# First row scores from three DMA queues, and a state-space model's decays as running sums on VectorE

### What is the reference?

```python
x = x + attention(layernorm(x))         # 16 heads of 16, softmax over 1024 keys
x = x + mixture(layernorm(x))           # 8 experts, top 1, and a shared one
x = x + state_space(layernorm(x))
x = x + mixture(layernorm(x))

def state_space(u):
    z, xBC, dt = split(u @ W_in.T)
    dt = softplus(dt + dt_bias)
    xBC = silu(causal_conv4(xBC) + b_conv)      # x, B, C
    A_dt = -exp(A_log) * dt
    # L[i, j] = exp(sum of A_dt over j < d <= i) for j <= i, else 0
    # Y = (C B^T * L) (x dt) within a chunk, plus what the state of the chunks before gives
    g = (Y + x * D) * silu(z)
    return g * rsqrt(mean(g * g) + 1e-5) * norm_w @ W_out.T
```

### What does the change do?

In the prologue the first stack's key parts are issued as soon as each of the three parts is there, the high query parts by GpSimd, the other query parts by ScalarE. The row scores go through the first key half for all units, then through the second. The last value projection and the two projections of the second quad are cut into parts that lie between row scores, the values are copied out by ScalarE in place of VectorE, and the maxima are turned after nine of the twelve early units.

For batches 1 to 3 the rates are transposed once, stored to DRAM, and loaded back into EM, broadcast over the partitions. VectorE makes the sums there in place, with a scan that adds and then multiplies by a triangle of zeros and ones. Two scans follow each of the first four tiles' taps, and the statistics of the batch before follow the second tile's. GpSimd applies its norm. Batch 0 keeps its matmuls. The order of ScalarE's work in batches 1 to 3 stays.

```diff
             load_x(0)
-            load_stacks(0, 1)
+            first_stacks()
+            def first_stacks():          # SyncE
+                for half in range(2):
+                    cols = slice(half * HALF, (half + 1) * HALF)
+                    for part, ready in ((0, hi_done), (1, mid_done), (2, split_done)):
+                        sp.wait_ge(ready, half + 1)
+                        for r in range(PARTS):
+                            if K_PART[r] == part:
+                                sp.dma_start(KS[HD * r:HD * r + HD, 0, :, cols], HML[P // 2:P, part, cols]).then_inc(stack_ready[0] if half else first_keys, 16)
+                for r in range(PARTS):
+                    sp.dma_start(QS[HD * r:HD * r + HD, 0, 1, :, :].rearrange("d m t -> d (m t)"),
+                                 HML[0:P // 2, Q_PART[r], HALF:2 * HALF]).then_inc(late_queries[0], 16)
...
             act.wait_ge(qk_ready, 2)
             high_part(0, None, 1, 6)
+            act.wait_ge(split_done, 1)
+            for r in range(PARTS):
+                if Q_PART[r] > 0:
+                    act.dma_start(QS[HD * r:HD * r + HD, 0, 0, :, :].rearrange("d m t -> d (m t)"),
+                                  HML[0:P // 2, Q_PART[r], 0:HALF]).then_inc(first_keys, 16)
+            for g in range(4):
+                act.wait_ge(v_ready, g + 1)
+                act.activation(VS[:, 2 * g:2 * g + 2, :], ps[:, g % 3, :].rearrange("p (t c) -> p t c", t=2), ACT.Copy).then_inc(tr0_out, 1)
...
-            for g in range(4):
-                project_v(0, g, 3 if g == 3 else 0, g % 3)
-            for half in range(2):
-                project_qk(0, 1, half, 1 + half, 7 - half)
-            pe.wait_ge(stack_ready[0], 16 * STACK_DMAS)
-            pe.wait_ge(first_keys, 16 * PARTS)
-            for n in range(MAX_UNITS):
-                row_scores(0, n)
+            for g in range(3):
+                project_v(0, g, 0, g)
+            pe.wait_ge(first_keys, 16 * (PARTS + 3))
+            pe.wait_ge(first_queries, 16 * 3)
+            for at, n in enumerate(BY_KEY_HALVES):
+                if at == MAX_UNITS // 2:
+                    pe.wait_ge(stack_ready[0], 16 * STACK_DMAS)
+                row_scores(0, n, at)
+                if at in PROJECT_AFTER:
+                    job, part = divmod(PROJECT_AFTER.index(at), 2)
+                    if job == 0:
+                        if part == 0:
+                            pe.wait_ge(tr0_out, PAIRS + 1)
+                        project_v(0, 3, 0, 0, range(part, part + 1))
+                    else:
+                        project_qk(0, 1, job - 1, job, 8 - job, range(part, part + 1))
             pe.wait_ge(late_queries[0], 16 * PARTS)
             pe.wait_ge(ident_bf_ready, 1)
-            transpose_maxima(0, FIRST_MAX_USE)
             for n in range(EARLY_UNITS):
                 row_scores(1, n)
+                if n == TURNED_AFTER:
+                    transpose_maxima(0, FIRST_MAX_USE)
...
                     for c in range(TB):
-                        decay(b, c)
                         last_transposes(b - 1, c)
...
+                def sum_rates(b, c):         # VectorE
+                    dve.tensor_tensor_scan(EM[:, c, :], EM[:, c, :], RA[:, 0, :, :].rearrange("p h c -> p (h c)"), 0.0,
+                                           ALU.add, ALU.mult).then_inc(em_ready, 1)
...
-                with dve.Fori(1, NB) as b:
+                for b in range(1, NB):
                     for ct in range(CT_TILES):
-                        if ct == CT_TILES - 1:
+                        taps_of(b, ct)
+                        if ct == 1:
                             dve.wait_ge(o_added, b * TB + 2)
-                        taps_of(b, ct)
-                    last_statistics(b - 1)
+                            last_statistics(b - 1)
+                            dve.wait_ge(ln_stat, 2 * NT + b * TB)
+                            last_moments()
+                        if ct == 0:
+                            dve.wait_ge(rate_rows, b * (16 * TB) + 16)
+                        if ct < CT_TILES - 1:
+                            sum_rates(b, 2 * ct)
+                            sum_rates(b, 2 * ct + 1)
                     stage(b)
-                    dve.wait_ge(ln_stat, 2 * NT + b * TB)
-                    decay_rows(b, 0)
-                    last_moments()
-                    decay_rows(b, 1)
-                    for c in range(TB):
-                        last_normalize(b - 1, c)
-                        if c + 2 < TB:
-                            decay_rows(b, c + 2)
                     mix_batch(b, b - 1)
...
+                def normalize_last(b):       # GpSimd
+                    pool.wait_ge(tr_ready, 2 * NT + b * TB + 2)
+                    for i in range(TB):
+                        pool.tensor_scalar(XN3[:, i, :], X[:, b * TB + i, :], MV[:, i, 0:1],
+                                           RS3[:, i:i + 1], ALU.subtract, ALU.mult).then_inc(xn_ready, 1)
```

More of the change, by code:

```diff
@@ L168, in shared_bank_uses @@
     return sorted(uses, key=lambda use: use[0])
-FIRST_MAX_USE, FIRST_USES = 8, 9
+FIRST_MAX_USE, FIRST_USES = 4, 5
+BY_KEY_HALVES = [2 * i for i in range(MAX_UNITS // 2)] + [2 * i + 1 for i in range(MAX_UNITS // 2)]
+PROJECT_AFTER, FIRST_REMAINDERS, TURNED_AFTER = (3, 5, 8, 10, 13, 15), (18, 22), 8
 USES = []
@@ L200, in build @@
         ys_dram = nc.dram_tensor("experts_y", [NB * S + MT * P, D], F32, kind="Internal").ap()
+        rates_dram = nc.dram_tensor("rates", [NT * DI], F32, kind="Internal").ap()
         def rows_of(dram, first, g):
@@ L385, in build @@
         late_queries = [sem(f"late_queries{j}") for j in range(NQ)]
-        first_keys = sem("first_keys")
+        first_keys, first_queries = sem("first_keys"), sem("first_queries")
         v_ready, vq_ready = sem("v_ready"), sem("vq_ready")
@@ L396, in build @@
         out_sem = sem("out_sem")
+        rate_rows = sem("rate_rows")
         tri_ready, zero_filled, table_step = sem("tri_ready"), sem("zero_filled"), sem("table_step")
@@ L453, in load_stacks @@
                         rows = slice(HD * r, HD * r + HD)
[L454 to L457, removed]
+                        if half:
                             sp.dma_start(KS[rows, slot, :, :].rearrange("d m t -> d (m t)"), HML[P // 2:P, K_PART[r], :]).then_inc(stack_ready[j], 16)
@@ L547, in move_c, with load_rates @@
                     sp.dma_start(CZ[0:SN, :], XC[SN:2 * SN, CT_TILES - 1, :]).then_inc(cz_ready, 16)
-                for b in range(NB):
+                def load_rates(b):
+                    for c in range(TB):
+                        t = b * TB + c
+                        sp.wait_ge(mtm_part, t - TB + 2)
+                        sp.dma_start(EM[:, c, :], rates_dram[t * DI:(t + 1) * DI].partition_broadcast(P)).then_inc(rate_rows, 16)
+                for b in range(NB):
+                    if b == 1:
+                        sp.wait_ge(cum_ready, 2)
+                        sp.dma_start(rates_dram.rearrange("(r c) -> r c", c=P), RA[:, 1, 0, :]).then_inc(rate_rows, 16)
+                        sp.wait_ge(rate_rows, 16)
+                    if b > 0:
+                        load_rates(b)
                     move_c(b)
@@ L605, in _ @@
                 first_norm_scale(0, k)
+            pool.wait_ge(hi_done, 1)
+            for r in range(PARTS):
+                if Q_PART[r] == 0:
+                    pool.dma_start(QS[HD * r:HD * r + HD, 0, 0, :, :].rearrange("d m t -> d (m t)"),
+                                   HML[0:P // 2, 0, 0:HALF]).then_inc(first_queries, 16)
+            pool.sem_inc(stack_ready[0], 16 * PARTS)
             pool.sem_inc(tr_out, 2)
@@ L645, in split_maxima @@
                 pool.tensor_tensor(NMP[:, 2, :], NR[:, :], NMP[:, 1, :], ALU.subtract).then_inc(nm_step, 1)
-            pool.wait_ge(misc_free, 6)
+            pool.wait_ge(tr0_out, PAIRS + 4)
             values(0, 0)
-            split(1, 0, 6)
-            split(1, 1, 7)
+            split(1, 0, 2)
+            split(1, 1, 3)
             pool.memset(ones_bf[:, :], 1.0).then_inc(tri_ready, 1)
@@ L800, in mix_batch @@
                     last_norm_scale(b)
-                with pool.Fori(0, NB) as b:
+                def normalize_last(b):
[3 more added lines that the diff above has]
+                                           RS3[:, i:i + 1], ALU.subtract, ALU.mult).then_inc(xn_ready, 1)
+                for b in range(NB - 1):
                     mix_batch(b)
+                    normalize_last(b)
+                mix_batch(NB - 1)
             mixture(0)
@@ L854, in _ @@
             high_part(0, None, 1, 6)
+            act.wait_ge(split_done, 1)
+            for r in range(PARTS):
+                if Q_PART[r] > 0:
[4 more added lines that the diff above has]
+                act.activation(VS[:, 2 * g:2 * g + 2, :], ps[:, g % 3, :].rearrange("p (t c) -> p t c", t=2), ACT.Copy).then_inc(tr0_out, 1)
             for half in range(2):
```

(66 more changed lines are left out.)

### Where does the old version spend its time?

One profiled execution on the slowest core, in us unless ns is written; L12 is line 12 of the kernel. 1 busy time (PEld: TensorE's weight loads), 2 busy tenths in 40 slices (PEclk: granted clock), 3 DMA queues, 4 the chain that ended last, 5 costly groups with the idle time before them and its releaser, 6 DMA issues.

```text
span 1771.8 us, 27312 instructions
## 1 busy us (share of the span) xinstructions
PE 1676.4 (95%) x8974; PEld 856.9 (48%) x8975; DVE 1245.3 (70%) x2382; ACT 936.2 (53%) x1871; POOL 548.4 (31%) x744
## 2 busy tenths in 40 slices
PE   6999999999999999999998999987989999989998
PEld 3233343333333333232275699544646464647995
DVE  5888878888898887888366433677685867764334
ACT  1377767777677766777832333245363637323331
POOL 3223012230123211110413466212515160644660
PEclk8799999999999999999999999999999999999999
DMA  3222212012222112220313322400000000043226
GB/s 97 53 36 38 37 37 57 19 23 37 61 37 37 25 17 34 37 37 2 96 66 119 104 94 90 139 19 1 1 7 1 6 1 24 1 180 97 93 86 205
DMA packets 68367, 95.14 MB, mean 54 GB/s; under 512 B 11514, under 2 KB 53371, under 8 KB 67996
## 3 DMA queue, kind: packets, MB, share of 16 engines
q1 hardware_dynamic: 58994, 71.85, 16.4%
q0 software_dynamic: 7488, 20.46, 3.7%
q10 hardware_dynamic: 1770, 1.33, 0.3%
HBM read 44.13 MB, written 22.81 MB: 38 GB/s over the span
## 4 chain that ended last, share of the span: by engine, by line
PE 75%; POOL 8%; issue 6%; DVE 6%; ACT 2%; DMA 1%; SPq 1%; DVEq 0%; POOLq 0%; ACTq 0%
PE ps L1162 14%; PE ps L1135 14%; PE ps L1150 13%; PE ps L1391 4%; PE ps L1483 3%; PE ps L1115 3%; PE ps L1343 3%; PE ps L1473 3%; PE ps L1297 2%; PE ps L1302 2%; POOL experts_y L721 2%; PE ps L1401 2%; POOL G L766 2%; POOL XR L716 2%; PE ps L1260 1%
## 5 line engine op out<-in xcount | busy, mean ns | idle before, releaser
L1651 DVE TENSOR_REDUCE MX<-ps 128x1 f32<-128x512 f32 x1024 | 644.5, 683 | 62.4 <-PE ps L1135 54.9
L875 ACT ACTIVATE PB<-ps 128x512 f32<-128x512 f32 x1024 | 543.8, 600 | 221.9 <-PE ps L1150 221.0
L1135 PE MATMUL ps<-KS,QS 96*128 96x512 bf16 x1024 | 400.3, 392 | 5.5 <-DVE MX L1651 3.2
L1150 PE MATMUL ps<-QS,KS 99*128 99x512 bf16 x1024 | 346.8, 381 | 2.3 <-ACT PB L875 2.3
L1162 PE MATMUL ps<-PB,VQ 128*32 128x512 f32 x2048 | 273.5, 605 | 0.1
L1135 PEld LDWEIGHTS ps<-KS,QS 96*128 96x128 bf16 x1024 | 99.3, 97 | 308.7 <-DVE MX L1651 240.2
L1150 PEld LDWEIGHTS ps<-QS,KS 99*128 99x128 bf16 x1024 | 99.6, 98 | 125.4 <-ACT PB L875 56.2
L1391 PE MATMUL ps<-XRT,WT 128*128 128x128 f32 x1248 | 152.3, 275 | 3.2 <-DVE WT L1891 3.2
L1391 PEld LDWEIGHTS ps<-XRT,WT 128*128 128x128 f32 x1248 | 145.6, 192 | 3.7 <-issue 2.1
L716 POOL DMA_INDIRECT XR<-experts_x,IDX x78 | 79.6, 1020 | 77.9 <-PE ps L1382 61.3
L1897 DVE TENSOR_TENSOR HT<-ps,SGR 128x256 f32<-128x256 f32 x78 | 33.1, 424 | 94.9 <-ACT SGR L955 94.9
(11 more groups left out here) (250 smaller groups left out, 2470.8 us busy)
## 6 DMA issues: line engine op xcount, KB each, us to landing
QS<-HML SPq DMA_DIRECT2D x192, 64.0 KB, 2.7
KS<-HML SPq DMA_DIRECT2D x90, 128.0 KB, 4.5
ARENA<-in_w_gu SPq DMA_DIRECT2D x16, 512.0 KB, 7.5
experts_x<-XS SPq DMA_DIRECT2D x16, 512.0 KB, 2.9
XS<-experts_y SPq DMA_DIRECT2D x16, 512.0 KB, 5.6
XIN<-in_x SPq DMA_DIRECT2D x16, 256.0 KB, 4.0
X<-in_x SPq DMA_DIRECT2D x4, 1024.0 KB, 10.7
WD<-in_w_down SPq DMA_DIRECT2D x2, 2048.0 KB, 9.6
```

The lines of the kernel that those rows point to most:

```text
L875: act.activation(PB[:, ks % 2, m, :], ps[:, (step * QH + m) % SCORE_BANKS, :], ACT.Exp, scale=float(HD) ** -0.5).then_inc(exp_done, 1)
L1135: pe.matmul(ps[:, ROW_BANK + unit % ROW_BANKS, :], QS[0:ROWS, q % STACKS, half, m, qt * P:(qt + 1) * P], KS[0:ROWS, q % STACKS, m, kh * HA ...
L1150: pe.matmul(ps[:, n % SCORE_BANKS, :], KS[0:SROWS, slot, m, kt * P:(kt + 1) * P], QS[0:SROWS, slot, half, m, :], start=True, stop=True).th ...
L1651: dve.tensor_reduce(MX[:, g % 2, n:n + 1], ps[:, ROW_BANK + unit % ROW_BANKS, :], AX.X, ALU.max).then_inc(max_taken, 1)
```

### What were the times without the change?

| | |
|---|---|
| time, median of 3 runs | 1779.1 us (1776.92 to 1779.38) |
| profiled execution, its own time | 1773.55 us |
| its span | 1771.8 us |
| TensorE busy | 1676.4 us (95%) |
| VectorE busy | 1245.3 us (70%) |
| ScalarE busy | 936.2 us (53%) |
| GpSimd busy | 548.4 us (31%) |
| ScalarE L997, exponential of a chunk's decays, 128x512 | x32, 598 ns each |
| ScalarE L1002, copy of transposed rows, 128x256 | x24, 385 ns each |

### What happened to the run time?

New time over old: 1.0091, so slower.

The changed kernel takes 1793.81 us (median of 4 runs, 1791.68 to 1797.32); beside it the kernel before took 1778.01 us (1775.69 to 1779.38). The ratio is 1.0091 with a 95% interval of 1.0076 to 1.0105, so 15.8 us slower. The profiled execution after took 1791.68 us, its span is 1789.6 us, against 1773.55 and 1771.8 us before.

The account below looks back on a forecast made before the run. VectorE's unbroken taps, which ScalarE's silu and TensorE's last gates wait for, were taken to bound batches 1 to 3. Prologue -9 us and batches +22.5 gave about +13 us: 1791 us, range 1778 to 1803.

Parts of the forecast that it names:

- The predicted way round: Whole kernel: prologue about -9 us, three batches +22.5 us, sum about +13 us; slower had chance 0.77.
- The prologue's start: Prologue: row scores start near 25 us instead of 32.61, about 7.7 us earlier.
- the last query parts: Prologue: the last three query parts leave ScalarE near 22.6 us, after its second high part, with some 2.3 us to land.
- The gain was put at 9 us: Prologue: earlier row scores and the removed 2.37 us gap, with 1 us taken back for shared engines, about -9 us.
- the maxima's turn: Prologue: it no longer interrupts the rows, which removes the 2.37 us gap ahead of the thirteen early units.
- The batches: Batches 1 to 3: 11.3 - 2.8 - 1, about 7.5 us longer each, +22.5 us for three.
- added VectorE work: Between the taps of each batch: statistics 2.70 us, moments 0.63 us and eight scans 8 us, 11.3 us.
- A scan over 512 columns: VectorE in batches 1 to 3: 0.8 to 1.2 us each, 1.0 in the middle, from 411 ns over 128 columns.
- The slack of the last tap: Batches 1 to 3: the last tap can come only about 2.8 us later before TensorE's last gates are held back.
- the stretch behind the gates: Batches 1 to 3: ScalarE's eight exponentials and eight copies, 7.9 us, already fill it; about 1 us is gained.

### Why the prediction held, and which of its steps missed

The main cause of the slower time is the place of the scans: they stand between the convolution's taps on VectorE, and ScalarE takes up its gates only behind copies and silus that wait for those taps. VectorE goes from a batch's first tap to its last without a pause, in 19.3 us before and in 32.4 us in the change. With eight scans of no use put between the taps of batches 1 to 3 in the kernel before, and nothing else changed, the kernel took 1796.96 us against 1777.2; with scans and statistics moved behind the taps, and GpSimd's norm back on VectorE, it took 1765.52 us against 1776.3, of which the prologue alone accounts for 6.8 us. With the statistics alone moved the time fell by 2 to 3 us, with scans and statistics by 11 to 12; the scans alone were not moved. The predicted way round (a prologue gain outweighed by three longer batches, +13 us) is what was measured, +15.8 us.

- **The prologue's start, forecast near 25 us for the first row scores.** It was 25.41 us, but by luck: the last query parts were to leave ScalarE near 22.6 us and to land 2.3 us later. ScalarE issued them from 19.11 us on, beside its second high part; the last went out at 20.45 us and took 4.91 us to land, and the two errors cancelled. The gain was put at 9 us and measured as 7.6 us at the first score of the steady loop; with the prologue changed alone the kernel took 6.8 us less than before. The step that failed is that the maxima's turn would no longer interrupt the rows: its gap of 2.37 us was moved, not removed. VectorE is idle for 2.52 us behind the early units, and TensorE waits 3.02 us for the load of the turned maxima.
- **The batches, forecast at +7.5 us each as 11.3 us of added VectorE work, less 2.8 of slack, less 1 gained behind the gates.** They grew by 8.2, 7.9 and 7.4 us; whole kernel against prologue alone, the decays cost 22.6 us where 22.5 were forecast. That the two agree so closely is luck in part, as errors of the terms cancel. The term that missed most is the added VectorE work: the last tap came 13.0 us later (37.9 against 24.9 us from the batch's first convolution matmul), not 11.3.
- **A scan over 512 columns, estimated at 1.0 us from one over 128.** It took 1.21 us. One row gave a duration and no slope; a second scan of the kernel, over 256 columns, gives the slope:

  From the trace after, by line: duration ns, shortest, median and longest.

```profile
L1848 DVE TENSOR_TENSOR_SCAN SC<-TE,zeros x2: 691/691/691, 946.8 to 1589.7; 128x256 f32<-128x256 f32 x2
L2104 DVE TENSOR_TENSOR_SCAN ARENA<-ARENA,RA x24: 1192/1206/1430, 1276.8 to 1502.9; 128x512 f32<-128x512 f32 x24
```

  From 256 to 512 columns that is (1206 - 691) / 256 = 2.0 ns a column. The taps' operation took 1285 ns over 1024 columns and, elsewhere in the same trace and with one input from the PSUM tile `ps`, 484 ns over 256: 1.04 ns a column. The Trainium skill, page "DVE: opcode table, instruction layouts, handler registers and perf-mode slots", section "Datapath and trigger behaviour", says that the built-in scan feeds its result back to an earlier stage and runs at half throughput. The trace agrees, with 2.0 against 1.04 ns.
- **The slack of the last tap, put at 2.8 us, and the stretch behind the gates, said to be filled by ScalarE's 598 and 385 ns, with 1 us to gain.** The slack was right: the last gate matmul ended 10.27 us later from the batch's start (43.21 against 32.94 us), 2.77 less than the 13.04 us of the tap. The gain was too small. ScalarE's eight exponentials and eight copies ran from 1308.22 to 1317.09 us before, paced by the decay matmuls, and from 1414.10 to 1420.55 after, 8.9 against 6.5 us. A pair now starts every 0.78 us though its two durations add up to 1.01: neighbours overlap. Of these 2.4 us 0.6 were lost again ahead of the first masked product, so 1.77 us were gained from the last gate on. From the batch's first convolution matmul to its first masked product that makes 13.04 - 2.77 - 1.77 = 8.50 us (43.9 to 52.4); the mixing behind it gave back some 0.6.
- **GpSimd's norm was not priced at all.** In the change it costs little: with the norm alone back on VectorE the kernel took 1789.85 us, 2 to 4 us less than the change, with intervals that overlap. But with the scans behind the taps it is the next bound, and the kernel stopped at 1781.95 us. Its price stood in the profile before: the same subtraction and multiplication of 128x256 on GpSimd took 1219 ns in attention, not the 549 ns of the mixture's add and multiply.

  By line, the kernel before and then the changed one:

```profile
L665 POOL TENSOR_SCALAR XN<-XIN,MV,RS x24: 1212/1219/1233, 135.4 to 581.7; 128x256 f32<-128x256 f32 x24
L706 POOL TENSOR_SCALAR XS<-X,NEGM,SRS x48: 546/549/2629, 961.6 to 1598.3; 128x256 f32<-128x256 f32 x48
```

```profile
L840 POOL TENSOR_SCALAR XN<-X,MV,RS x24: 1212/1534/4229, 1291.2 to 1509.4; 128x256 f32<-128x256 f32 x24
```

- **What stays open.** About 3 us of the lead were gone between batch 0's first convolution matmul and batch 1's. Most of it is not the new code: that stretch took 117.0 us in the change, 116.3 with the prologue changed alone and 116.2 in the kernel before with its idle scans, whose code is the same up to there, but 114.1 in the profile of the kernel before. The granted clock over it was 0.97 in that profile, 0.93 in the change and 0.94 in the other two. What sets it there was not tried.

### What carries over to other kernels?

Before work is put into an engine's idle time, ask what stands behind that engine's next result: in the change VectorE stood idle for 13.7 us behind the taps, and 13 us of work among them cost 8 us a batch; behind them, with the norm kept off GpSimd, it cost nothing. When one wait is taken away, price the next at once, by a row of the same operation and the same operands; here it was GpSimd's norm, and with both moved the loss was gone. And take an operation's price from two lengths, not one.

### What did the runs show of the hardware that was not expected?

GpSimd and VectorE slowed each other. A tile of the norm took 1.21 us beside an idle VectorE and up to 4.23 us beside taps and scans; the taps, 1.285 us, rose to 1.465 us beside the norm, and the scans from 1.21 to 1.43. With the norm back on VectorE no tap took over 1.286 us. The Trainium skill, page "SBUF — State Buffer", section "Who interferes with whom", says that a VectorE instruction with two inputs in SBUF contends with a GpSimd instruction that reads SBUF, because the second input comes through the shared read interface. The runs agree, with the numbers just given.

TensorE's clock was lower behind its waits. In the kernel before, the gates' 32 matmul passes took 14.12 us in one piece at a granted clock of 1.00, 2.4 GHz. In the change 16 of them, behind a wait of 5.39 us for ScalarE, took 8.78 us at a mean of 0.81, so partly at 1.2 GHz. With the statistics alone moved, the last 8, behind a wait of 2.36 us, took 5.40 us at a mean of 0.68; in the change the last 8, behind a wait of 1.91 us, took 3.70 us at 1.00. Over the time from a batch's first convolution matmul to its first masked product the granted clock was 1.00 before and 0.90 in the change.
